# Cross attention of a Perceiver block: scores from split queries and keys, or from whole fp32 ones

## The chip, the cores and the metric

The kernel runs on one core of a Trainium2 chip. The metric is the device time of one execution in microseconds; before the change three runs took 711.10, 711.95 and 713.97, median 711.95. TensorE does the matmuls, VectorE, ScalarE and GpSimd the elementwise work, SyncE issues the transfers. Each engine works through its own list in order and waits on semaphores that the others raise.

## What is computed

A block of three parts, each added to a residual stream of 32 sequences of 32 rows and 256 columns: cross attention to a context of 257 rows per sequence, self attention with rotary embedding (16 heads of 64), and a mixture of experts (64 routed, 8 chosen, 2 shared). The change touches the first alone:

```python
x = x + xattn(layernorm(x), ctx_1024, wq, bq, wk, bk, wv, bv, wo, bo)

def xattn(x_q, x_kv, ...):                  # x_q (32, 32, 256), x_kv (32, 257, 256)
    q = split_heads(x_q @ wq.T + bq)        # 16 heads of 16
    k = split_heads(x_kv @ wk.T + bk)
    v = split_heads(x_kv @ wv.T + bv)
    scores = einsum('bhqd,bhkd->bhqk', q, k) / sqrt(16)
    out = einsum('bhqk,bhkd->bhqd', softmax(scores), v)
    return merge_heads(out) @ wo.T + bo
```

## The kernel before

Precision. Most matmuls have operands of type fp32r, which holds fewer bits than fp32. The kernel splits such an operand into a high part, rounded to that type, and a low part, the remainder, and adds the products of the parts. ScalarE writes the high part out of PSUM, VectorE subtracts it from PSUM and writes the remainder, GpSimd does the same for weights with two products.

The cross attention is a loop of 32 steps, one per sequence b. All 16 heads of a sequence are handled together in four groups g of four heads. A group's stationary operand is a block matrix: 4 heads x 32 queries in its 128 columns, and a query's 16 numbers only in the rows of its own head, zeros elsewhere (GpSimd makes it with a mask, `q_blocks`). The 64 rows of a group are half of the 128 rows of one of two query halves m. The keys of a group (tile `kT`, 258 columns: 256 keys, the last key, one column of padding) are stacked: the high parts in the 64 rows of the group, the low parts in the 64 other rows. The queries are stacked too: `queries_twice` on ScalarE copies the high query block into the other 64 rows, so one matmul on 128 rows multiplies the high queries by both parts of the keys, and a second one does so for the low queries (lines L1349, L1350). That is eight matmuls of 258 columns per step.

Order of work in one step, each engine by its own list:

- TensorE: scores of b (waits for keys, query blocks and their copies), mix of the probabilities of b-1 with the values (L1360), keys and values of b+1 (L1278 to L1280, the helper `parts`), transposes of the probabilities of b (L1374), transposes of the context of b+2 (L1315).
- VectorE: negative maxima of the scores (L888), low part of the context (L881), normalising b-2 (L930, four products), taking the own heads' sums of b-1 (L921), reciprocals and the part of the last key (L906, L909), the last key's column (L893), the low parts of the keys of b+1 (L897, four), one half of the copy of the transposed probabilities (L935).
- ScalarE: four exponentials (L605), the copies of the queries (L591), the high parts of the keys of b+1 (L584, four), the values (L596), the other half of the transposed probabilities (L611), the high part of the context of b+2 (L577).
- GpSimd: query blocks of b+1 (L401, four products) once the scores of b are done, then a piece of the self attention's weights is split (L407, L409); in the last eight steps also pieces of a bias (L448 to L456).
- SyncE: context two steps ahead, weights for GpSimd.

Values and context transposes use the same PSUM bank (`WORK`), so the context transposes wait for L596. Ahead of the loop VectorE makes the layer norm, the low parts of the queries (L876) and of all last keys (L976), and copies out the value rows of the last key (L979). The sync queue waits for that copy, stores it and loads it back broadcast, and only then goes on to the later context loads (L267).

The self attention (after about 330 us) already has matmuls of the form that the change brings here: `head_scores` (L1513) multiplies plain fp32 operands on 64 rows, alternating between the lower and the upper 64 partitions.

Of the kernel before, what the change touches and what calls it, by code (L numbers as in the profile page):

```python
# [50 lines left out]
def perceiver(nc, a, out):  # L51
    ctx = ExitStack()
    with ctx:
# [3 lines left out]
        def sem(name):  # L57
# [41 lines left out]
        q_hi = sb("q_hi", [P, KD, T], F32R, stack=x1)  # L99
        q_lo = sb("q_lo", [P, KD, T], F32R, stack=x1)  # L100
        headmask = sb("headmask", [P, HX // KD, S], stack=x1)
        cl = sb("cl", [B, D], stack=x1)
        clT_hi = sb("clT_hi", [P, KD, P], F32R, stack=x1)
        clT_lo = sb("clT_lo", [P, KD, P], F32R, stack=x1)
        kl = sb("kl", [P, NG, B], F32R, stack=x1)
# [7 lines left out]
        kT = sb("kT", [P, NG, SK + 1], F32R, stack=x1)  # L113
        v = [sb(f"v{i}", [P, KC, D], stack=x1) for i in range(2)]
        qd_hi = [sb(f"qd_hi{i}", [P, KD, HX // KD, S], F32R, stack=x1) for i in range(2)]
        qd_lo = [sb(f"qd_lo{i}", [P, KD, HX // KD, S], F32R, stack=x1) for i in range(2)]

        bva_hi, bva_lo = ([u[:].rearrange("p m h q -> p (m h q)").rearrange("p (j c) -> p j c", c=P),
                           w[:].rearrange("p k c -> p (k c)").rearrange("p (j c) -> p j c", c=P)]
                          for u, w in ((qd_hi[0], cT_hi), (qd_lo[0], cT_lo)))  # L120
# [88 lines left out]
        names += """wT_ps wT_hi_ready wT_lo_ready bcol_ps bcol_ready xT_ps xT_hi_ready xT_lo_ready q_ps q_hi_ready  # L209
            q_lo_ready qd_ready qs_ready xb_ready""".split()  # L210

        names += """clT_ps clT_hi_ready clT_lo_ready kl_ps kl_hi_ready kl_lo_ready vl_ps vl_ready vl_out vb_in""".split()

        names += """cT_ps cT_hi_ready cT_lo_ready k_ps k_hi_ready k_ready v_ps v_ready s_ps nmax_ready probs_ready pT_ps
# [28 lines left out]
        def f32(t):  # L243
            return t.bitcast(F32)
# [135 lines left out]
        def _(pool):  # L380
# [12 lines left out]
            pool.wait_ge(s["mask_ready"], 1)  # L393

            def q_blocks(b, par):
# [29 lines left out]
            pool.wait_ge(s["q_lo_ready"], 2)  # L425
# [3 lines left out]
            for r in range(4):  # L429
                if r == 1:  # L430
                    pool.wait_ge(s["q_lo_ready"], 4)
# [117 lines left out]
        def _(act):  # L549
# [19 lines left out]
            def queries_hi(u):  # L569
                act.wait_ge(s["q_ps"], u + 1)  # L570
                m, n = u % 2, u // 2
                nc.scalar.activation(q_hi[:, m, n * HT:(n + 1) * HT], ps[:, 4 + m], ACT.Identity,
                                     bias=bq[:, m:m + 1]).then_inc(s["q_hi_ready"], 1)
# [5 lines left out]
            def keys_hi(n):  # L579

                act.wait_ge(s["k_ps"], n + 1)
                for e in range(2):
                    for m in range(KD):
                        nc.scalar.activation(kT[HALF[e], 2 * m + e, 0:KC * P], ps[HALF[e], KB, m * KC * P:(m + 1) * KC * P], ACT.Identity,  # L584
                                             bias=bk[HALF[e], m:m + 1]).then_inc(s["k_hi_ready"], 1)

            def queries_twice(b, par):

                act.wait_ge(s["qd_ready"], b + 1)
                for e in range(2):  # L590
                    ins = nc.scalar.activation(qd_hi[par][HALF[1 - e]][:, :, e * HG:(e + 1) * HG], qd_hi[par][HALF[e]][:, :, e * HG:(e + 1) * HG], ACT.Copy)  # L591
                ins.then_inc(s["qs_ready"], 1)
# [20 lines left out]
            def step(b, par, first=False, last=False, ctx=True):  # L613
                softmax(b, par, first)
                if first:
                    queries_hi(2)
                    queries_hi(3)
                if not last:
                    queries_twice(b + 1, 1 - par)
                    keys_hi(b + 1)  # L620
# [23 lines left out]
            queries_hi(0)  # L644
            queries_hi(1)
# [5 lines left out]
            for e in range(2):  # L651
                for m in range(KD):
                    nc.scalar.activation(kl[HALF[e], 2 * m + e], ps[HALF[e], 3, m * B:(m + 1) * B], ACT.Identity,
                                         bias=bk[HALF[e], m:m + 1]).then_inc(s["kl_hi_ready"], 1)
            keys_hi(0)
# [3 lines left out]
            queries_twice(0, 0)  # L659
# [167 lines left out]
        def _(dve):  # L827
            nc.vector.memset(warm[:], 1.0).then_inc(s["warmed"], 1)
            nc.vector.memset(f32(kT[:]), 0.0)
# [890 lines left out]
```

## Time and profile before

| | before |
|---|---|
| median of 3 runs (lowest, highest) | 711.95 us (711.10, 713.97) |
| span of the profiled execution | 711.9 us |
| TensorE busy | 650.6 us, 91% |
| VectorE busy | 577.0 us, 81% |
| ScalarE busy | 392.8 us, 55% |
| GpSimd busy | 410.6 us, 58% |
| chain that ended last | TensorE 50%, VectorE 31%, issue 12% |

The span is the time from the first to the last instruction of one profiled execution; the profile gives no other time of it, and it lies at the median of the runs. Busy shares are means over three parts with different limits: cross attention to about 300 us, self attention to about 480 us, experts from there on. A matmul's row begins at its issue, and rows overlap since matmuls are pipelined; the spacing of the starts is what a matmul costs in a row of them. A fp32 matmul (not fp32r) leaves two records.

### The profile page before, as it was taken

How to read it: one execution, taken by the hardware profiler on the slowest of the kernel's cores; microseconds unless marked ns; L12 is line 12 of the kernel's file. 1: busy time of each engine (PE TensorE's matmuls, PEld its weight loads, DVE VectorE, ACT ScalarE, POOL GpSimd, SP SyncE). 2: the span in 40 equal slices, each digit the busy share in tenths (PEclk: the TensorE clock that was granted, in tenths of full speed). 3: DMA queues.
4: the chain of work that ended last, by engine and by line, in shares of the span. 5: the costliest groups of instructions: out<-in, count | busy, mean ns of one | idle time of the engine just before them, and what ended most of it. 6: DMA issues, size and time to landing. Idle time of an engine off the chain costs nothing.

```text
span 711.9 us, 13645 instructions
## 1 busy us (share of the span) xinstructions
PE 650.6 (91%) x4270; PEld 564.9 (79%) x4270; DVE 577.0 (81%) x1169; ACT 392.8 (55%) x880; POOL 410.6 (58%) x471
## 2 busy tenths in 40 slices
PE   6789999998898888987999998899999999999997
PEld 5688888888788777876888887788888888888885
DVE  7889999999999999888777779674767777776783
ACT  4676777777766666614444435646444444444441
POOL 2574555554446778333666666703777777777960
PEclk9999999999999999999999999988999999999999
DMA  5521111111111110010000000100296556555501
GB/s 186 167 57 54 48 44 44 44 44 50 46 57 46 44 37 1 1 46 29 1 1 1 0 0 16 45 1 16 61 229 155 133 144 149 145 137 133 141 22 59
DMA packets 38543, 46.88 MB, mean 66 GB/s; under 512 B 6810, under 2 KB 29940, under 8 KB 38260
## 3 DMA queue, kind: packets, MB, share of 16 engines
q1 hardware_dynamic: 38516, 46.54, 24.4%
q8 instruction: 14, 0.23, 0.1%
q14 instruction: 13, 0.11, 0.1%
HBM read 45.18 MB, written 1.34 MB: 65 GB/s over the span
## 4 chain that ended last, share of the span: by engine, by line
PE 50%; DVE 31%; issue 12%; ACT 3%; DMA 2%; DVEq 1%; SPq 1%
PE ps L1278 14%; PE ps L1279 13%; PE ps L1280 13%; DVE xn L930 10%; DVE kT L897 6%; PE ps L1349 2%; ACT sc L700 2%; PE ps L1503 2%; DVE osum L921 2%; PE ps L1513 1%; DVE nmax L888 1%; PE ps L1350 1%; DMA c_raw<-in_ctx 1%; DVE oT_lo L1062 1%; DVE lastpv L909 1%
## 5 line engine op out<-in xcount | busy, mean ns | idle before, releaser
L1208 DVE TENSOR_TENSOR h_lo<-hid,h_hi 128x512 fp32r<-128x512 f32 x80 | 72.5, 945 | 62.4 <-ACT h_hi L792 62.4
L495 POOL TENSOR_TENSOR w_hi<-w_raw,ones 128x256 fp32r<-128x256 f32 x80 | 76.2, 952 | 72.3 <-PE ps L1280 72.3
L401 POOL TENSOR_TENSOR qd_hi<-q_hi,headmask 128x256 fp32r<-128x256 f32 x64 | 45.1, 726 | 118.7 <-PE ps L1350 100.1
L792 ACT ACTIVATE h_hi<-hid 128x512 fp32r<-128x512 f32 x80 | 46.3, 624 | 81.0 <-PE ps L1280 78.6
L605 ACT ACTIVATE probs<-ps,nmax 128x257 f32<-128x257 f32 x128 | 59.0, 474 | 54.5 <-DVE nmax L888 54.5
L497 POOL TENSOR_TENSOR w_lo<-w_raw,w_hi 128x256 fp32r<-128x256 f32 x80 | 83.7, 1046 | 6.3
L930 DVE TENSOR_TENSOR xn<-osum,rsum 32x64 f32 (+1 forms) x128 | 73.5, 575 | 2.1
L483 POOL TENSOR_TENSOR rot<-rcos,rbias 128x512 f32<-128x512 f32 x28 | 36.0, 1285 | 68.0 <-DVE rcos L1021 68.0
L782 ACT ACTIVATE hid<-ps,hbias 128x512 f32<-128x512 f32 x80 | 54.9, 688 | 33.6 <-PE ps L1280 30.7
L1224 DVE TENSOR_TENSOR hid<-hid,cwb 128x512 f32<-128x512 f32 x64 | 71.9, 1160 | 0.8 <-ACT hid L782 0.6
L1278 PE MATMUL ps<-xT_hi,w_hi 128*128 128x512 f32 x160 | 64.1, 400 | 3.9 <-ACT sc L700 3.1
L1279 PE MATMUL ps<-xT_lo,w_hi 128*128 128x512 f32 x160 | 63.9, 399 | 0.0
L1280 PE MATMUL ps<-xT_hi,w_lo 128*128 128x512 f32 x160 | 63.6, 398 | 0.0
L1278 PE MATMUL ps<-h_hi,w_hi 128*128 128x512 f32 x160 | 63.1, 395 | 0.0
L1280 PE MATMUL ps<-h_hi,w_lo 128*128 128x512 f32 x160 | 63.1, 394 | 0.0
L1279 PE MATMUL ps<-h_lo,w_hi 128*128 128x512 f32 x160 | 63.0, 394 | 0.0
L1349 PE MATMUL ps<-kT,qd_hi 128*128 128x258 f32 x128 | 36.2, 313 | 27.8 <-DVE kT L897 24.8
L1360 PE MATMUL ps<-v,probsT 128*128 128x64 f32 x512 | 60.7, 272 | 0.7 <-ACT probsT L611 0.7
L1360 PEld LDWEIGHTS ps<-v,probsT 128*128 128x128 f32 x512 | 59.8, 191 | 0.9 <-ACT probsT L611 0.9
L584 ACT ACTIVATE kT<-ps,bcol 64x256 fp32r<-64x256 f32 x128 | 53.2, 464 | 9.1 <-PE ps L1280 8.3
L897 DVE SCALAR_TENSOR_TENSOR kT<-ps,bcol,kT 64x256 fp32r<-64x256 f32 x128 | 56.4, 480 | 2.1 <-ACT kT L584 1.1
L1349 PEld LDWEIGHTS ps<-kT,qd_hi 128*128 128x128 f32 x128 | 24.7, 193 | 35.0 <-DVE kT L897 31.7
(227 smaller groups left out, 1888.2 us busy)
## 6 DMA issues: line engine op xcount, KB each, us to landing
cwb<-cw_scratch SPq DMA_DIRECT2D x64, 256.0 KB, 3.9
c_raw<-in_ctx SPq DMA_DIRECT2D x32, 256.0 KB, 2.6
w_raw<-in_L_ffn_w SPq DMA_DIRECT2D x64, 128.0 KB, 3.4
wraw<-in_L_attn_qkv_w SPq DMA_DIRECT2D x24, 128.0 KB, 2.1
w_raw<-in_L_ffn_sw SPq DMA_DIRECT2D x16, 128.0 KB, 2.5
resid<-in_x SPq DMA_DIRECT2D x2, 512.0 KB, 3.9
vb<-vl_scratch SPq DMA_DIRECT2D x4, 256.0 KB, 4.9
w_raw<-in_L_attn_qkv_b SPq DMA_DIRECT2D x1, 1024.0 KB, 7.8
```

The lines of the kernel that those rows point to most:

```text
L495: nc.gpsimd.tensor_tensor(hi, raw, one, ALU.mult).then_inc(s["ffn_hi_ready"], 1)
L497: return nc.gpsimd.tensor_tensor(lo, raw, f32(hi), ALU.subtract)
L605: nc.scalar.activation(probs[:, g], ps[:, g, 0:SK], ACT.Exp, bias=nmax[:, g:g + 1], accum_out=sums[par][:, g:g + 1]).then_inc(s["probs_rea ...
L897: ins = nc.vector.scalar_tensor_tensor(kT[HALF[1 - e], 2 * m + e, 0:KC * P], ps[HALF[e], KB, m * KC * P:(m + 1) * KC * P], bk[HALF[e], m:m ...
L930: ins = nc.vector.tensor_tensor(dst, osum[par][hp], rsum[par][hp].unsqueeze(2).to_broadcast([S, NG, DX]), ALU.mult)
L1208: nc.vector.tensor_tensor(h_lo[par][:, cols], hid[par][:, cols], f32(h_hi[par][:, cols]), ALU.subtract)\
L1224: nc.vector.tensor_tensor(hid[par][:, cols], hid[par][:, cols], cwb[slot][:, cols], ALU.mult).then_inc(s["prod_ready"], 1)
L1278: nc.tensor.matmul(outp, wh, xh, start=first, stop=False)
L1279: nc.tensor.matmul(outp, wh, xl, start=False, stop=False)
L1280: return nc.tensor.matmul(outp, wl, xh, start=False, stop=last)
L1349: nc.tensor.matmul(ps[:, g, 0:SK + 1], qh, kT[:, g], start=True, stop=False)
L1360: ins = nc.tensor.matmul(ps[:, OB, g * GW:(g + 1) * GW], probsT[:, g, c], v[par][:, c, g * GW:(g + 1) * GW], start=c == 0, stop=c == KC - 1)
```

## The change

Queries and keys stay plain fp32. There are no low parts of queries, keys and last keys, no second copy of the query block; the keys of a pair of groups lie in one 128-partition tile, and each group's scores are one fp32 matmul on its own 64 rows. In one step eight matmuls become four, and they alternate between lower and upper half. The bias parts of a later stage get buffers of their own, as the query blocks are smaller now.

```diff
-        kT = sb("kT", [P, NG, SK + 1], F32R, stack=x1)
+        kT = sb("kT", [P, KD, SK + 1], stack=x1)
...
             def q_blocks(b, par):
-                for src, dst in ((q_hi, qd_hi[par]), (q_lo, qd_lo[par])):
-                    one = f32(src[:, :, bass.ds(b * S, S)])
-                    sl = [one[:, m] for m in range(KD)]
-                    for m in range(KD):
-                        ins = nc.gpsimd.tensor_tensor(dst[:, m], sl[m].unsqueeze(1).to_broadcast([P, HX // KD, S]),
-                                                      headmask[:], ALU.mult)
-                ins.then_inc(s["qd_ready"], 1)
+                nc.gpsimd.tensor_tensor(qd[par][:], q[:, :, bass.ds(b * S, S)].unsqueeze(2).to_broadcast([P, KD, HG, S]),
+                                        halfmask[:].unsqueeze(1).to_broadcast([P, KD, HG, S]), ALU.mult).then_inc(s["qd_ready"], 1)
...
-            def keys_hi(n):
+            def keys(n):
                 act.wait_ge(s["k_ps"], n + 1)
-                for e in range(2):
-                    for m in range(KD):
-                        nc.scalar.activation(kT[HALF[e], 2 * m + e, 0:KC * P], ps[HALF[e], KB, m * KC * P:(m + 1) * KC * P], ACT.Identity,
-                                             bias=bk[HALF[e], m:m + 1]).then_inc(s["k_hi_ready"], 1)
-
-            def queries_twice(b, par):
-                act.wait_ge(s["qd_ready"], b + 1)
-                for e in range(2):
-                    ins = nc.scalar.activation(qd_hi[par][HALF[1 - e]][:, :, e * HG:(e + 1) * HG], qd_hi[par][HALF[e]][:, :, e * HG:(e + 1) * HG], ACT.Copy)
-                ins.then_inc(s["qs_ready"], 1)
+                for m in range(KD):
+                    ins = nc.scalar.activation(kT[:, m, 0:KC * P], ps[:, KB, m * KC * P:(m + 1) * KC * P], ACT.Identity,
+                                               bias=bk[:, m:m + 1])
+                ins.then_inc(s["k_act"], 1)
...
-            def queries_lo(u):
-                m, n = u % 2, u // 2
-                dve.wait_ge(s["q_hi_ready"], u + 1)
-                nc.vector.scalar_tensor_tensor(q_lo[:, m, n * HT:(n + 1) * HT], ps[:, 4 + m], bq[:, m:m + 1],
-                                               f32(q_hi[:, m, n * HT:(n + 1) * HT]), ALU.add, ALU.subtract).then_inc(s["q_lo_ready"], 1)
...
-            def keys_lo(n):
-                nc.vector.tensor_copy(kT[:, :, SK - 1:SK], f32(kl[:, :, bass.ds(n, 1)]))
-                for e in range(2):
-                    dve.wait_ge(s["k_hi_ready"], n * 4 + (e + 1) * KD)
-                    for m in range(KD):
-                        ins = nc.vector.scalar_tensor_tensor(kT[HALF[1 - e], 2 * m + e, 0:KC * P], ps[HALF[e], KB, m * KC * P:(m + 1) * KC * P],
-                                                             bk[HALF[e], m:m + 1], f32(kT[HALF[e], 2 * m + e, 0:KC * P]), ALU.add, ALU.subtract)
-                ins.then_inc(s["k_ready"], 1)
+            def last_key(n):
+                dve.wait_ge(s["s_ps"], n * KD)
+                nc.vector.tensor_copy(kT[:, :, SK - 1:SK], kl[:, :, bass.ds(n, 1)]).then_inc(s["k_last"], 1)
...
             def scores(b, par):
-                pe.wait_ge(s["k_ready"], b + 1)
+                pe.wait_ge(s["k_act"], b + 1)
+                pe.wait_ge(s["k_last"], b + 1)
                 pe.wait_ge(s["qd_ready"], b + 1)
-                pe.wait_ge(s["qs_ready"], b + 1)
-                for g in range(NG):
-                    m, h = g // 2, (g % 2) * HG
-                    qh = qd_hi[par][:, m, h:h + HG].rearrange("p h q -> p (h q)")
-                    ql = qd_lo[par][:, m, h:h + HG].rearrange("p h q -> p (h q)")
-                    nc.tensor.matmul(ps[:, g, 0:SK + 1], qh, kT[:, g], start=True, stop=False)
-                    ins = nc.tensor.matmul(ps[:, g, 0:SK + 1], ql, kT[:, g], start=False, stop=True)
-                    if g % 2:
-                        ins.then_inc(s["s_ps"], 1)
+                for m in range(KD):
+                    for e in range(2):
+                        ins = nc.tensor.matmul(ps[:, 2 * m + e, 0:SK + 1], qd[par][HALF[e], m].rearrange("p h q -> p (h q)"),
+                                               kT[HALF[e], m], start=True, stop=True)
+                    ins.then_inc(s["s_ps"], 1)
```

How the lists change, at three places. First VectorE in one whole step of the loop, from the maxima (`nmax`) to the copy of transposed probabilities, before:

```order
L888 TENSOR_REDUCE nmax<-ps 128x2 x2
L881 TENSOR_TENSOR cT_lo<-ps,cT_hi 128x512
L930 TENSOR_TENSOR xn<-osum,rsum 32x4x16 x4
L921 TENSOR_TENSOR osum<-ps,lastpv 32x64 x4
L906 RECIPROCAL rsum<-sums 128x4
L909 TENSOR_TENSOR lastpv<-vb,probs 128x64
L893 CAST kT<-kl 128x4
L897 SCALAR_TENSOR_TENSOR kT<-ps,bcol,kT 64x256 x4
L935 COPY probsT<-ps 128x512
```

The same step of VectorE in the changed kernel (its own line numbers):

```order
L868 TENSOR_REDUCE nmax<-ps 128x2 x2
L861 TENSOR_TENSOR cT_lo<-ps,cT_hi 128x512
L905 TENSOR_TENSOR xn<-osum,rsum 32x4x16 x4
L896 TENSOR_TENSOR osum<-ps,lastpv 32x64 x4
L881 RECIPROCAL rsum<-sums 128x4
L884 TENSOR_TENSOR lastpv<-vb,probs 128x64
L874 COPY kT<-kl 128x2
L910 COPY probsT<-ps 128x512
```

The four remainders of the keys are gone; what TensorE waits for from this list is now the copy of the last key (`kT<-kl`), and the rest keeps its order.

Second ScalarE in one step, from the exponentials (`probs`) to the high part of the context, before:

```order
L605 ACTIVATE probs,sums<-ps,nmax 128x257 x4
L591 ACTIVATE qd_hi<-qd_hi 64x2x128 x2
L584 ACTIVATE kT<-ps,bcol 64x256 x4
L596 ACTIVATE v<-ps 128x512
L611 ACTIVATE probsT<-ps 128x512
L577 ACTIVATE cT_hi<-ps 128x512
```

And in the changed kernel:

```order
L594 ACTIVATE probs,sums<-ps,nmax 128x257 x4
L579 ACTIVATE kT<-ps,bcol 128x256 x2
L585 ACTIVATE v<-ps 128x512
L600 ACTIVATE probsT<-ps 128x512
L573 ACTIVATE cT_hi<-ps 128x512
```

The copies of the queries are gone, and ahead of the values (`v`) stand two copies of keys on 128 partitions in place of four on 64.

Third TensorE, from the transposes of the probabilities to the mix (`v,probsT`), before (the pair L1349, L1350 stands four times in a row):

```order
L1374 MATMUL ps<-ident,probs 128x128 x8
L1312 ISA
L1315 MATMUL ps<-ident,c_raw 128x128 x4
L1349 MATMUL ps<-kT,qd_hi 128x258
L1350 MATMUL ps<-kT,qd_lo 128x258
```

And in the changed kernel:

```order
L1338 MATMUL ps<-ident,probs 128x128 x8
L1280 ISA
L1283 MATMUL ps<-ident,c_raw 128x128 x4
L1314 MATMUL ps<-kT,qd 128x258 x4
L1324 MATMUL ps<-v,probsT 128x64 x8
```

Four score matmuls stand where eight stood, between the same neighbours.

## Rows read from the trace of the kernel before

**Rows 1.** Busy time (instructions) of each engine in a stretch, granted clock, DMA
```profile
53.10:220.70 167.60, 150.91 (x1200) 139.94 (x1200) 160.06 (x381) 124.26 (x340) 84.67 (x120) 1.00 0.15 47
```

**Rows 2.** TensorE's timeline (start us, us): first score matmul of steps 2 and 32
```profile
36.85 0.36 PE L1349 MATMUL ps<-kT,qd_hi 128*128 128x258 f32 x1
...
291.11 0.39 PE L1349 MATMUL ps<-kT,qd_hi 128*128 128x258 f32 x1 [0.41 <-DVE kT L897]
```

**Rows 3.** VectorE's timeline in one step of the loop
```profile
204.84 1.29 DVE L888 TENSOR_REDUCE nmax<-ps 128x2 f32<-128x514 f32 x2
...
206.89 2.41 DVE L930 TENSOR_TENSOR xn<-osum,rsum 32x64 f32 x4
209.33 0.92 DVE L921 TENSOR_TENSOR osum<-ps,lastpv 32x64 f32<-32x64 f32 x4
...
210.49 0.16 DVE L893 CAST kT<-kl 128x4 fp32r x1
210.67 1.78 DVE L897 SCALAR_TENSOR_TENSOR kT<-ps,bcol,kT 64x256 fp32r<-64x256 f32 x4
212.48 0.69 DVE L935 COPY probsT<-ps 128x512 f32<-128x512 f32 x1
```

**Rows 4.** TensorE's timeline in the same step; in brackets idle time and who ended it
```profile
204.06 0.39 PE L1349 MATMUL ps<-kT,qd_hi 128*128 128x258 f32 x1 [0.76 <-DVE kT L897]
...
205.13 1.89 PE L1360 MATMUL ps<-v,probsT 128*128 128x64 f32 x16
206.91 0.39 PE L1278 MATMUL ps<-cT_hi,wT_hi 128*128 128x256 f32 x1
...
209.88 1.09 PE L1374 MATMUL ps<-ident,probs 128*128 128x128 f32 x8
211.00 0.66 PE L1315 MATMUL ps<-ident,c_raw 128*128 128x128 f32 x4
212.50 0.39 PE L1349 MATMUL ps<-kT,qd_hi 128*128 128x258 f32 x1 [0.85 <-DVE kT L897]
```

**Rows 5.** VectorE's timeline, the four normalising products in a late step
```profile
259.64 2.87 DVE L930 TENSOR_TENSOR xn<-osum,rsum 32x64 f32<-32x64 f32 x4
```

**Rows 6.** ScalarE's timeline in the step of rows 3
```profile
208.64 1.69 ACT L584 ACTIVATE kT<-ps,bcol 64x256 fp32r<-64x256 f32 x4 [0.27 <-PE ps L1280]
210.35 0.60 ACT L596 ACTIVATE v<-ps 128x512 f32<-128x512 f32 x1
```

**Rows 7.** TensorE's timeline around the self attention's scores, and their first two records
```profile
346.54 0.40 PE L1278 MATMUL ps<-wqkv_hi,xtT_hi 128*128 128x512 f32 x1
...
347.01 0.40 PE L1280 MATMUL ps<-wqkv_hi,xtT_lo 128*128 128x512 f32 x1
347.33 2.06 PE L1513 MATMUL ps<-qkT 64*128 64x128 f32 x32
349.32 1.97 PE L1523 MATMUL ps<-pTd,va 128*64 128x128 f32 x32
351.22 0.50 PE L1278 MATMUL ps<-wqkv_hi,xtT_hi 128*128 128x512 f32 x1
351.55 0.40 PE L1279 MATMUL ps<-wqkv_lo,xtT_hi 128*128 128x512 f32 x1
...
347.33 0.38 PE L1513 MATMUL ps<-qkT 64*128 64x128 f32 x2
```

**Rows 8.** By source line: records, duration ns least/median/most, first and last start
```profile
L1513 PE MATMUL ps<-qkT x256: 272/272/373, 330.9 to 455.6; 64*128 64x128 f32 x128
L1350 PE MATMUL ps<-kT,qd_lo x128: 278/281/419, 25.4 to 292.0; 128*128 128x258 f32 x128
```

**Rows 9.** Ahead of the loop: VectorE's timeline, and one piece of the waiting chain
```profile
14.90 1.40 DVE L876 SCALAR_TENSOR_TENSOR q_lo<-ps,bcol,q_hi 128x512 fp32r<-128x512 f32 x2
20.36 0.86 DVE L976 SCALAR_TENSOR_TENSOR kl<-ps,bcol,kl 64x32 fp32r<-64x32 f32 x4
...
28.69 7.64 DMA c_raw<-in_ctx
```

More of the change, by code:

```diff
@@ L110, in perceiver @@
         cT_lo = sb("cT_lo", [P, KD, KC * P], F32R, stack=x1)
-        kT = sb("kT", [P, NG, SK + 1], F32R, stack=x1)
+        kT = sb("kT", [P, KD, SK + 1], stack=x1)
         v = [sb(f"v{i}", [P, KC, D], stack=x1) for i in range(2)]
[L115 to L120, printed above, removed]
+        qd = [sb(f"qd{i}", [P, KD, HG, S], stack=x1) for i in range(2)]
+        bva_rest = [sb(f"bva_rest{i}", [P, 4, P], F32R, stack=x1) for i in range(2)]
+        bva_hi, bva_lo = ([u, w[:].rearrange("p k c -> p (k c)").rearrange("p (j c) -> p j c", c=P)]
+                          for u, w in ((bva_rest[0][:], cT_hi), (bva_rest[1][:], cT_lo)))
         nmax = sb("nmax", [P, NG], stack=x1)
@@ L207, in perceiver @@
         names += """norm_step std_ready xn_ready""".split()
[L209 to L214, printed above, removed]
+        names += """wT_ps wT_hi_ready wT_lo_ready bcol_ps bcol_ready xT_ps xT_hi_ready xT_lo_ready q_ps
+            q_ready qd_ready halfmask_ready xb_ready""".split()
+        names += """clT_ps clT_hi_ready clT_lo_ready kl_ps kl_ready vl_ps vl_ready vl_out vb_in""".split()
+        names += """cT_ps cT_hi_ready cT_lo_ready k_ps k_act k_last v_ps v_ready s_ps nmax_ready probs_ready pT_ps
             pT_act pT_dve lastpv_ready o_ps o_taken o_scaled""".split()
@@ L567, in weight_hi, with queries @@
                 nc.scalar.activation(wT_hi[:, w].rearrange("p k o -> p (k o)"), ps[:, W_BANK[w]], ACT.Copy).then_inc(s["wT_hi_ready"], 1)
-            def queries_hi(u):
+            def queries(u):
                 act.wait_ge(s["q_ps"], u + 1)
                 m, n = u % 2, u // 2
-                nc.scalar.activation(q_hi[:, m, n * HT:(n + 1) * HT], ps[:, 4 + m], ACT.Identity,
-                                     bias=bq[:, m:m + 1]).then_inc(s["q_hi_ready"], 1)
+                nc.scalar.activation(q[:, m, n * HT:(n + 1) * HT], ps[:, 4 + m], ACT.Identity,
+                                     bias=bq[:, m:m + 1]).then_inc(s["q_ready"], 1)
             def ctx_hi(n):
@@ L615, in step @@
                 if first:
-                    queries_hi(2)
-                    queries_hi(3)
+                    queries(2)
+                    queries(3)
                 if not last:
-                    queries_twice(b + 1, 1 - par)
-                    keys_hi(b + 1)
+                    keys(b + 1)
                     values(b + 1, 1 - par)
@@ L643, in _ @@
             act.wait_ge(s["bcol_ready"], 1)
-            queries_hi(0)
-            queries_hi(1)
+            queries(0)
+            queries(1)
             norm_std(TT // 2, TT)
@@ L650, in _ @@
             act.wait_ge(s["k_zero"], 1)
-            for e in range(2):
-                for m in range(KD):
-                    nc.scalar.activation(kl[HALF[e], 2 * m + e], ps[HALF[e], 3, m * B:(m + 1) * B], ACT.Identity,
-                                         bias=bk[HALF[e], m:m + 1]).then_inc(s["kl_hi_ready"], 1)
-            keys_hi(0)
+            for m in range(KD):
+                ins = nc.scalar.activation(kl[:, m], ps[:, 3, m * B:(m + 1) * B], ACT.Identity, bias=bk[:, m:m + 1])
+            ins.then_inc(s["kl_ready"], 1)
+            keys(0)
             values(0, 0)
```

38 lines of the change are left out of this document (15 added, 23 removed).

## The prediction

> **What bounds the kernel now.** I read the stages first. In the cross attention the window over twenty of its 32 steps shows VectorE busy 160.06 of 167.60 us and TensorE 150.91, at a granted clock of 1.00 [rows 1]. The steps follow each other at (291.11 - 36.85) / 30 = 8.475 us between the score matmuls of the second step and of the last one [rows 2]. Then I read one step engine by engine. On VectorE the eight pieces of a step (maxima 1.29, the remainder of the context up to 206.89, four normalising products 2.41, four sums 0.92, two small ones, the last key 0.16, four remainders of the keys 1.78, a copy 0.69) stand end to end from 204.84 to 213.17, where the next step's maxima are due [rows 3]. On TensorE the same step has one hole, 0.85 us in front of the score matmuls at 212.50, and the profile puts it down to VectorE's line L897, the remainders of the keys, which end at 212.45 [rows 3, 4]. So the loop is a circle: remainders of the keys, scores, maxima, the rest of VectorE's work, remainders of the next keys. VectorE sets the period, and TensorE is 0.85 us behind it.
>
> **The change, part by part.**
>
> *VectorE.* The four L897 per step go (1.78 us), and with them the hole on TensorE. What TensorE then awaits of VectorE is the copy of the last key. The path from the first maxima to the end of that copy is 210.65 - 204.84 = 5.81 us [rows 3]. If the maxima start 0.78 us after the first score matmul, as now (204.06 to 204.84), the next scores could start 0.78 + 5.81 + 0.04 = 6.63 us after this step's. The worst row of the four products, with GpSimd busy all through, is 2.87 in place of 2.41 [rows 5]; that makes it 7.09. The new wait of VectorE ahead of that copy is for scores whose maxima it has already taken, so nothing stands behind it.
>
> *TensorE, without the hole.* From the row of one step [rows 4]: scores 1.07 (204.06 to 205.13), the mix of the step before 1.78 (to 206.91), keys and values 2.97 (to 209.88), the transposes of the probabilities and the wait behind them 1.12 (to 211.00), the four context transposes. Those are spaced 0.11, so 0.44. Sum 7.38. Three things move it.
>
> First, the wait inside the 1.12. The context transposes share a bank with the values and wait for ScalarE's copy of them, which stands behind four copies of keys (208.64 + 1.69) and ends at 210.95 [rows 6]. Two copies of the full 128 partitions take half, 0.85, so the keys are out at 209.49. The values, whose last matmul starts 0.12 ahead of the 209.88 and whose reader follows about 0.32 later, are ready at 210.08 and copied by 210.68. The eight transposes at 0.11 end their issue at 210.76. The wait of 0.24 is gone: -0.24. ScalarE also loses the two copies of queries; nothing waits for it elsewhere in the step.
>
> Second, the scores. The rows of the self attention have this very form: fp32 matmuls on 64 rows, alternating halves. Its 16 matmuls give 32 records (two for each) between 347.33 and 349.32, so 62 ns a record, and the first two start together (one row, two records, 0.38 long in all) [rows 7]. Records run in pairs, one per half, a pair each 0.125 us at 128 columns. A record of 128 columns lasts 272 ns, about as long as one of today's split matmuls of 258 columns, 281 [rows 8]: it streams as if each column took two turns. So a record of 258 columns should keep the pace of a split matmul of 512, which is 0.235 (346.54 to 347.01 is two of them) [rows 7]. Eight records in four pairs: 4 x 0.235 = 0.94. To this comes the change between whole array and halves: the last whole matmul starts at 347.01 and the halves at 347.33, 0.32 where its pace is 0.235; and back, 351.22 to 351.55 is 0.33 where the pace is 0.235 [rows 7]. I take 0.10 at the start of a group after a change and 0.10 at its end, so 1.14 from the first score to the mix, against 1.07: +0.07.
>
> Third, around it: 0.09 ahead of the first score, which today's hole covers and tomorrow's full engine doesn't, and 0.10 for the mix's first weights, which can't be fetched early: +0.19.
>
> The Trainium skill (TensorEngine Tiling (Array Packing), Key Properties) states that changing the tiling mode drains TensorE; this speaks against the change, and the 0.32 and 0.33 in rows 7 agree with it. Were there no such drain, the sum would be 0.3 us a step smaller.
>
> Sum: 7.38 - 0.24 + 0.07 + 0.19 = 7.40 us. That is over the 6.63 (7.09) of VectorE's path, so TensorE becomes the bound and VectorE gets slack.
>
> Bounds for the one thing that no row shows, a 64-row fp32 record with 258 columns. From below: it keeps the 0.12 of a split matmul with 258 columns, the nearest row in columns; the scores are then 4 x 0.12 + 0.2 = 0.68. From above: no pairing, eight records of 0.235 one after another, 1.88 + 0.2 = 2.08. I take 1.14, since the self attention's rows share form, rows and alternation, and differ in columns alone.
>
> *GpSimd.* One product per step in place of four, begun as now when the scores are done. What may gain by it is VectorE's four normalising products, 2.41 or 2.87 us by how long GpSimd runs beside them [rows 3, 5]. Since VectorE has slack I count nothing. Were VectorE still the bound, it would be worth at most 2.41 - 0.92 = 1.5 us a step, if they became as quick as the four sums of the same shape [rows 3].
>
> *Before the loop.* VectorE loses two remainders of queries (1.40) and four of the last keys (0.86), both ahead of the value row of the last key [rows 9]. That row's store is what the sync queue waits for, and behind it stands the context load that lands last before the second step (28.69, 7.64 us) [rows 9]. Bounds: 0 if that load is paced by the transfers beside it, 2.26 if all of it comes through. I take 2.0, because the load's issue moves with the queue.
>
> *Elsewhere.* One GpSimd sum for the mask, and other buffers for the bias of the values: off the path. Stages after 330 us have the same instructions.
>
> Total: 30 x (8.475 - 7.40) = 32.3, plus 2.0: 34.3 us. The profiled execution's span is 711.9, equal to the median of the runs, 711.95, so nothing around it is to be added. 711.9 - 34.3 = 677.6, so **678 us**.
>
> **The rivals.**
>
> *A record costs one turn per column.* Scores 0.68, step 6.94, still over VectorE's 6.63: 30 x 0.46 = 14 us better, 664. For it: the 62 ns a record may be bounded by weights instead of columns. Against: the 272 ns.
>
> *Changing the tiling costs more than 0.1 on each side*, because here it happens every 7 us between transposes, scores and mix: another 0.2 on each of two changes, step 7.8, 690. For it: no row has whole transposes right ahead of halves. Against: both kinds of change that rows 7 show agree on about 0.1.
>
> *No pairing.* The long streams of one half block the other, scores 2.08, step 8.34: 30 x 0.135 + 2 = 6, so 706. Against: the two records of one start. The Trainium skill (FP8 and Floating Point Precision, TensorE Precision Notes) counts four passes through the array for true fp32. By that alone, four matmuls of four passes are twice today's eight of one, and only pairing brings them back to today's.
>
> *Slower.* No pairing, and no weights loaded behind a running record: each of eight records pays 0.235 and the 0.10 of a first one, 2.70 + 0.1 = 2.80, step 9.06. TensorE then is the bound by more than VectorE ever was: 30 x 0.585 = 17.6 less 2.0, 727. It decides from a step of 8.54 on, that is from scores of 2.28 us. For it: each matmul leaves two records, both on the same 64 rows [rows 7]. Against: in the self attention 32 records go at 62 ns, which leaves no room for it.
>
> **How the numbers follow.** Forecast 0.62 (its own range 672 to 688), one turn 0.10, dearer changes 0.14, no pairing 0.08, slower 0.06. A measurement of this kernel tells about 0.5% from no change, 3.6 us. The first three are faster; 706 is near that bound, so I split it, 0.04 faster and 0.04 same. Faster 0.90, same 0.04, slower 0.06. The range goes from 664 to 702, which leaves out the last two cases and the edges of the others, under 0.2.
>
> **What would show it.** Right: in the new profile the steps are 7.2 to 7.6 us apart; the scores' eight records stand in four pairs about 0.235 apart; TensorE has no hole ahead of them, or one under 0.15 us; VectorE idles ahead of its maxima by 0.3 to 1 us; the context transposes follow those of the probabilities without a wait; the second step's scores start near 34.8. Wrong: the records follow singly or 0.12 apart (the bounds); TensorE waits for VectorE's last key or ScalarE's keys (then the bound has not moved); the steps after the loop differ.

## The result and the profile after

| | before | after |
|---|---|---|
| median of 4 runs (lowest, highest) | 711.89 us (711.10, 713.97) | 677.37 us (672.90, 682.40) |
| span of the profiled execution | 711.9 us | 673.0 us |
| its score matmuls of the second step start at | 36.85 | 34.64 |
| from there to those of the last step, 30 steps | 254.26 | 222.50 |
| from there to the end | 420.84 | 415.90 |
| TensorE, VectorE busy | 650.6, 577.0 us | 639.9, 488.7 us |
| ScalarE, GpSimd busy | 392.8, 410.6 us | 337.4, 347.0 us |

The ratio is 0.950, with a 95% interval of 0.947 to 0.953: faster by 34.5 us between the medians, where 34 had been forecast (678). The spans differ by 38.9: 31.8 of it in the loop, 2.2 ahead of it, and 4.9 behind it. Behind the loop the instructions are the same. What differs there is TensorE's granted clock, 1.00 in the mean after and 0.98 before, and with it TensorE's busy time, 394.8 against 400.7 us. The same kernel run again (experiment 5) takes 421.3 us there at 0.98, so these 4.9 us are not the change's.

The page's first part gives busy time, share of the span and instructions, its fourth the chain that ended last:

```profile
PE 639.9 (95%) x4270; PEld 551.6 (82%) x4270; DVE 488.7 (73%) x1033; ACT 337.4 (50%) x750; POOL 347.0 (52%) x376
...
PE 79%; DVE 11%; ACT 4%; DMA 2%; issue 2%; SPq 1%; DVEq 0%; ACTq 0%
```

VectorE had 31% of that chain and has 11%; TensorE went from 50% to 79%. The loop shows why. These are two stretches of it (busy time and instructions of TensorE, its weight loads, VectorE, ScalarE, GpSimd, then granted clock and DMA): from the second step's scores to the third's, and the 29 steps after that:

```profile
34.64:45.07 10.43, 10.43 (x61) 9.44 (x61) 3.92 (x11) 4.33 (x13) 3.49 (x5) 0.67 0.12 38
45.07:257.14 212.07, 212.07 (x1737) 193.96 (x1737) 156.93 (x435) 129.82 (x377) 81.91 (x113) 1.00 0.17 49
```

From 45.07 on TensorE is busy for all of the 212.07 us, at 7.31 us a step, and VectorE for 156.93. Where VectorE was the fuller one [rows 1], TensorE has no hole left. The step ahead of that took 10.43, with the granted clock at 0.67 in the mean, so at the lower of its two levels (1.2 in place of 2.4 GHz) for a good part of it; this had not been forecast.

One step of TensorE, the one that answers to [rows 4] (start us, us from the first start to the last end):

```profile
177.19 1.14 PE L1314 MATMUL ps<-kT,qd 64*128 64x258 f32 x8
178.26 2.00 PE L1324 MATMUL ps<-v,probsT 128*128 128x64 f32 x16
...
180.07 0.36 PE L1246 MATMUL ps<-cT_hi,wT_hi 128*128 128x256 f32 x1
...
183.03 1.04 PE L1338 MATMUL ps<-ident,probs 128*128 128x128 f32 x8
183.96 0.65 PE L1283 MATMUL ps<-ident,c_raw 128*128 128x128 f32 x4
184.54 0.71 PE L1314 MATMUL ps<-kT,qd 64*128 64x258 f32 x4
```

No row carries a bracket: the hole ahead of the scores is gone. (A wait of a quarter of a microsecond need not leave a bracket on TensorE's rows, as they overlap; the third experiment has one.) And VectorE in the same step, to be read beside [rows 3]:

```profile
177.93 1.29 DVE L868 TENSOR_REDUCE nmax<-ps 128x2 f32<-128x514 f32 x2 [0.89 <-PE ps L1314]
179.14 0.68 DVE L861 TENSOR_TENSOR cT_lo<-ps,cT_hi 128x512 fp32r<-128x512 f32 x1
179.85 1.36 DVE L905 TENSOR_TENSOR xn<-osum,rsum 32x64 f32 x4
181.24 0.93 DVE L896 TENSOR_TENSOR osum<-ps,lastpv 32x64 f32<-32x64 f32 x4
...
182.41 0.16 DVE L874 COPY kT<-kl 128x2 f32 x1
183.66 0.69 DVE L910 COPY probsT<-ps 128x512 f32<-128x512 f32 x1 [1.10 <-PE ps L1338]
```

Now VectorE waits for TensorE twice, 0.89 us ahead of the maxima and 1.10 ahead of the copy. The last key is out at 182.57, two microseconds before the next scores at 184.54. The circle through VectorE is open, and TensorE's own list sets the period. VectorE has far less slack at another place: the keys also need its low part of the context (`cT_lo`), which ends at 179.82, and they start at 180.07, so 0.25 us later.

### The profile page after: what moved, and what is told of

Its sections match the earlier page's. It is cut to its first block, busy times and chain, and to the rows that moved or that the text cites. A ratio compares the mean times of both kernels' runs of the same rounds, so it can differ in the third digit from the quotient of the medians.

```text
span 673.0 us, 13218 instructions
## 1 busy us (share of the span) xinstructions
PE 639.9 (95%) x4270; PEld 551.6 (82%) x4270; DVE 488.7 (73%) x1033; ACT 337.4 (50%) x750; POOL 347.0 (52%) x376
## 4 chain that ended last, share of the span: by engine, by line
PE 79%; DVE 11%; ACT 4%; DMA 2%; issue 2%; SPq 1%; DVEq 0%; ACTq 0%
PE ps L1246 19%; PE ps L1247 18%; PE ps L1248 18%; PE ps L1324 9%; PE ps L1314 5%; PE ps L1338 4%; PE ps L1283 2%; ACT sc L686 2%; PE ps L1476 1%; PE ps L1466 1%; DMA c_raw<-in_ctx 1%; DVE rsin L994 1%; DVE rcos L989 1%; DMA w_raw<-in_L_xattn_wq 1%; DVE pTd L1024 1%
## 5 line engine op out<-in xcount | busy, mean ns | idle before, releaser
L398 POOL TENSOR_TENSOR qd<-q,halfmask 128x256 f32<-128x256 f32 x32 | 23.2, 725 | 149.6 <-PE ps L1314 131.0
L1324 PEld LDWEIGHTS ps<-v,probsT 128*128 128x128 f32 x512 | 61.2, 196 | 11.6 <-issue 10.4
L1324 PE MATMUL ps<-v,probsT 128*128 128x64 f32 x512 | 65.6, 283 | 0.7 <-ACT probsT L600 0.7
L868 DVE TENSOR_REDUCE nmax<-ps 128x2 f32<-128x514 f32 x64 | 41.4, 688 | 31.0 <-PE ps L1314 31.0
L905 DVE TENSOR_TENSOR xn<-osum,rsum 32x64 f32 (+1 forms) x128 | 50.1, 391 | 2.0
L579 ACT ACTIVATE kT<-ps,bcol 128x256 f32<-128x256 f32 x64 | 26.9, 472 | 39.6 <-PE ps L1248 39.6
L910 DVE COPY probsT<-ps 128x512 f32<-128x512 f32 x32 | 22.1, 691 | 26.8 <-PE ps L1338 26.1
L1246 PE MATMUL ps<-wqkv_hi,xtT_hi 128*128 128x512 f32 x96 | 39.5, 411 | 0.8 <-DVE rsin L994 0.8
```

The source lines that it names most:

```text
L905: ins = nc.vector.tensor_tensor(dst, osum[par][hp], rsum[par][hp].unsqueeze(2).to_broadcast([S, NG, DX]), ALU.mult)
L1246: nc.tensor.matmul(outp, wh, xh, start=first, stop=False)
L1324: ins = nc.tensor.matmul(ps[:, OB, g * GW:(g + 1) * GW], probsT[:, g, c], v[par][:, c, g * GW:(g + 1) * GW], start=c == 0, stop=c == KC - 1)
```

## The experiments

The first theory: the time came from VectorE's four remainders, since with them the step ends on VectorE; with them gone TensorE's list is the step, and the new scores cost TensorE no more than the old because the two halves of the array (its lower and its upper 64 rows) work side by side. The rivals: that the gain lies in the scores' form itself, or that something else that was relieved (GpSimd's products, ScalarE's copies) brought it. The first four kernels were run on one chip with the kernel before (median 711.25 of 7 runs), the other four on another (713.34 of 11).

**1. The kernel before without the remainders.** VectorE leaves the keys' low parts out, so the scores are computed without them; TensorE waits for ScalarE's high parts in their place. All else is as before, split matmuls and GpSimd's four products too.

```diff
 def keys_lo(n):
-    nc.vector.tensor_copy(kT[:, :, SK - 1:SK], f32(kl[:, :, bass.ds(n, 1)]))
-    for e in range(2):
-        ... four scalar_tensor_tensor ...
-    ins.then_inc(s["k_ready"], 1)
+    nc.vector.tensor_copy(kT[:, :, SK - 1:SK], f32(kl[:, :, bass.ds(n, 1)])).then_inc(s["k_ready"], 1)
 def scores(b, par):
     pe.wait_ge(s["k_ready"], b + 1)
+    pe.wait_ge(s["k_hi_ready"], (b + 1) * NG)
```

> The kernel before with VectorE's four key remainders per step taken out and nothing else; the low parts of the keys are left out of the scores. Theory (VectorE set the period, TensorE's own list is the next bound at about 7.4 us): steps 7.3 to 7.5 us apart in place of 8.475, no hole of TensorE ahead of the scores, and since nothing ahead of the loop changes, 711.9 - 30 x 1.07 = 680 us. Rival (the gain of the change came from the fp32 scores on TensorE or from GpSimd's fewer products): steps stay above 8.0 us, 700 us or more.

Measured: 684.86 us (682.59 to 688.29), ratio 0.964 (0.959 to 0.970). The mean of 19 steps is 7.44 us, and of the seven late ones, in which GpSimd also makes pieces of a bias, 7.53. (The step behind these has no context to transpose and is left out here and below.) TensorE in one step and at the start of the next:

```profile
179.22 0.36 PE L1344 MATMUL ps<-kT,qd_hi 128*128 128x258 f32 x1
...
180.26 1.89 PE L1355 MATMUL ps<-v,probsT 128*128 128x64 f32 x16
181.96 0.36 PE L1272 MATMUL ps<-cT_hi,wT_hi 128*128 128x256 f32 x1
...
184.93 1.03 PE L1369 MATMUL ps<-ident,probs 128*128 128x128 f32 x8
186.12 0.65 PE L1309 MATMUL ps<-ident,c_raw 128*128 128x128 f32 x4 [0.16 <-ACT v L596]
186.53 0.36 PE L1344 MATMUL ps<-kT,qd_hi 128*128 128x258 f32 x1
```

The hole of 0.85 us ahead of the scores [rows 4] is gone with nothing else altered. What is left of waiting is 0.16 us for ScalarE's values, and in every other step the scores start 0.34 behind the last transpose in place of 0.03, for which the profile names no engine. This edit alone brings 26 us of the 34.5. The first half of the theory held. The time came out 5 us over what was expected; the step from the second scores to the third took 8.31 us in this profile, at a granted clock of 0.86.

This run also shows what the old scores cost TensorE when it need not wait: 2.74 us from the first score to the keys (181.96 - 179.22), and 0.03 from the last transpose to the first score (186.50 to 186.53). In the changed kernel it is 2.88 (180.07 - 177.19) and 0.20. So the second half of the theory holds only nearly: the new form is dearer for TensorE itself by 0.3 us a step, and what it gains, it gains by what it spares the other engines.

**2. The changed kernel with the remainders put back**, written to a tile that nobody reads, while the scores stay plain fp32 in halves.

```diff
+krest = sb("krest", [P, KD, KC * P], F32R, stack=x1)
...
 def last_key(n):
     dve.wait_ge(s["s_ps"], n * KD)
-    nc.vector.tensor_copy(kT[:, :, SK - 1:SK], kl[:, :, bass.ds(n, 1)]).then_inc(s["k_last"], 1)
+    nc.vector.tensor_copy(kT[:, :, SK - 1:SK], kl[:, :, bass.ds(n, 1)])
+    dve.wait_ge(s["k_act"], n + 1)
+    for e in range(2):
+        for m in range(KD):
+            ins = nc.vector.scalar_tensor_tensor(krest[HALF[1 - e], m], ps[HALF[e], KB, m * KC * P:(m + 1) * KC * P],
+                                                 bk[HALF[e], m:m + 1], kT[HALF[e], m, 0:KC * P], ALU.add, ALU.subtract)
+    ins.then_inc(s["k_last"], 1)
```

> The changed kernel with four products of the old remainders' shape put back on VectorE per step, behind the copy of the last key and ahead of the signal for TensorE; their results are not used. Theory (TensorE bound; in the changed kernel VectorE's last key is out 5.4 us after the first score and TensorE comes for it at 7.3): 1.78 us more end at about 7.25, so the steps stay at 7.3 to 7.5 us, and only the late steps, in which GpSimd slows the normalising products to 2.3 us, go to about 8.1: 673 + 7 x 0.8 = 679 us. Rival (the remainders by themselves were the gain): steps return to 8.4 us everywhere, 705 us.

Measured: 693.78 us (690.60 to 696.52), ratio 0.975 (0.970 to 0.980). The 7.50 us of the earlier steps are as expected, the seven late steps are not: 8.96 in the mean, and the time missed by 15 us. VectorE in a late step, and TensorE at its end:

```profile
237.98 1.29 DVE L869 TENSOR_REDUCE nmax<-ps 128x2 f32<-128x514 f32 x2
239.30 0.69 DVE L862 TENSOR_TENSOR cT_lo<-ps,cT_hi 128x512 fp32r<-128x512 f32 x1
240.03 2.95 DVE L912 TENSOR_TENSOR xn<-osum,rsum 32x64 f32<-32x64 f32 x4
...
244.35 1.78 DVE L879 SCALAR_TENSOR_TENSOR krest<-ps,bcol,kT 64x256 fp32r<-64x256 f32 x4
...
246.23 1.11 PE L1321 MATMUL ps<-kT,qd 64*128 64x258 f32 x7 [1.15 <-issue]
```

VectorE stands end to end again, the remainders end at 246.13, and the scores start at 246.23 after 1.15 us of idle TensorE. The profile names "issue" there, but the end of the remainders just before is what they had to wait for. In an earlier step of this run the four products take 1.41 in place of 2.95:

```profile
182.84 1.41 DVE L912 TENSOR_TENSOR xn<-osum,rsum 32x64 f32 x4
```

So the change relieved VectorE twice, and the second relief does not come from the remainders: in the first experiment, which lacks them but keeps GpSimd's four products, VectorE's four still take 2.30. With the remainders in place and GpSimd doing one product a step, VectorE would just about keep up in 20 steps (7.50 against 7.33) and not in the late ones. Seven steps of 8.96 - 7.31 and twenty of 0.17 make 15 us, and the run is 16 over the changed kernel.

**3. The halves in turn: lower, lower, upper, upper.** The theory here was that only the alternation in TensorE's list brings the pairs about.

```diff
-for m in range(KD):
-    for e in range(2):
+for e in range(2):
+    for m in range(KD):
         ins = nc.tensor.matmul(ps[:, 2 * m + e, 0:SK + 1], qd[par][HALF[e], m]..., kT[HALF[e], m], start=True, stop=True)
-    ins.then_inc(s["s_ps"], 1)
+        if e:
+            ins.then_inc(s["s_ps"], 1)
```

> The changed kernel with the four score matmuls in another order: both of the lower half, then both of the upper half. Theory (records of the two halves run in pairs, and only the alternation makes pairs): eight records one after another, at 0.22 us each, 1.9 to 2.0 us from the first score to the mix in place of 1.07, steps 8.1 to 8.2 us, 673 + 30 x 0.88 = 699 us; if one record at the turn still finds a partner, 0.2 us less a step, 693. Rival (a record of this form is simply cheap, in whatever order): steps 7.3 us, 673.

Measured: 689.41 us (685.60 to 690.24), ratio 0.968 (0.963 to 0.974), steps of 7.58, the seven late ones of 7.87. That theory fell: 0.25 us a step, not 0.8. TensorE's records of the scores in one step:

```profile
180.67 1.35 PE L1314 MATMUL ps<-kT,qd 64*128 64x258 f32 x8
181.95 1.22 PE L1325 MATMUL ps<-v,probsT 128*128 128x64 f32 x9
```

The eight starts are 0, 0.213, 0.321, 0.535, 0.539, 0.752, 0.760 and 0.974 us after the first. The trace raises the semaphore of the upper half at the fourth and at the last of them, so they read as two rows of four: lower 0, 0.321, 0.539, 0.760, upper 0.213, 0.535, 0.752, 0.974. The upper half's first matmul, third in the list, starts before the lower half's second, at 0.213 against 0.539. In every other step, the next one among them, the halves even start 0.013 apart, and from the first score to the mix it is 1.08, as with alternation (1.07). So the halves run side by side whatever the order.

What the order costs is a wait for VectorE. That next step:

```profile
188.29 1.15 PE L1314 MATMUL ps<-kT,qd 64*128 64x258 f32 x8
...
189.49 1.29 DVE L868 TENSOR_REDUCE nmax<-ps 128x2 f32<-128x514 f32 x2 [1.37 <-PE ps L1314]
190.69 0.68 DVE L861 TENSOR_TENSOR cT_lo<-ps,cT_hi 128x512 fp32r<-128x512 f32 x1
...
191.43 0.19 PEld L1246 LDWEIGHTS ps<-cT_hi,wT_hi 128*128 128x128 f32 x1 [0.20 <-DVE cT_lo L861]
```

The signal for the first maxima comes with the third matmul in place of the second, so the maxima start 1.20 after the first score, where in the changed kernel they start 0.74 after it. The low part of the context behind them ends at 191.37, and the keys start at 191.43: the 0.25 us of slack that VectorE had there are used up. Scores and mix take 3.14 in every one of these steps against 2.88, whether the halves start together (1.08 and 2.06) or 0.21 apart (1.28 and 1.86). The late steps lose 0.56 each, as there TensorE also waits for VectorE's sums (L896).

**4. Whole rows: one fp32 matmul per group on all 128 rows**, against query blocks with zeros in the other half. GpSimd makes two products in place of one for it.

```diff
-qd = [sb(f"qd{i}", [P, KD, HG, S], stack=x1) for i in range(2)]
+qd = [sb(f"qd{i}", [P, KD, HX // KD, S], stack=x1) for i in range(2)]
...
-ins = nc.tensor.matmul(ps[:, 2 * m + e, 0:SK + 1], qd[par][HALF[e], m]..., kT[HALF[e], m], start=True, stop=True)
+ins = nc.tensor.matmul(ps[:, 2 * m + e, 0:SK + 1], qd[par][:, m, e * HG:(e + 1) * HG]..., kT[:, m], start=True, stop=True)
```

> The changed kernel with the scores as fp32 matmuls on all 128 rows: a query block of 128 rows with zeros in the other half, made by two GpSimd products, so no change between whole array and halves, and no pairs. Theory: eight records at 0.22 us plus 0.1 for the first, 1.86 us from the first score to the mix, but about 0.3 us a step of changes between tilings saved: steps 7.9 us, 673 + 30 x 0.6 = 691 us. Rival (changing the tiling costs nothing): steps 8.15 us, the same as with the halves in turn, 698.

Measured: 692.39 us (690.61 to 693.06), ratio 0.973 (0.969 to 0.978), steps of 7.86. The scores, and the first mix matmul behind them:

```profile
184.77 1.98 PE L1318 MATMUL ps<-kT,qd 128*128 128x258 f32 x8
186.59 0.78 PE L1328 MATMUL ps<-v,probsT 128*128 128x64 f32 x6
```

The same eight records now follow singly, about 0.218 apart, and take 1.82 to the mix. In the changed kernel two start together:

```profile
177.19 0.49 PE L1314 MATMUL ps<-kT,qd 64*128 64x258 f32 x2
```

The pairing is real: 1.82 against 1.07 in this step, 1.75 in every other one, 0.53 in the mean of the whole step. The price of the change of tiling (from matmuls on the whole array to matmuls on halves and back) falls out too: the last record of the whole rows starts 0.218 ahead of the mix, and the mix's first two records are 0.056 apart; behind the halves it is 0.306 and 0.160. Both together are 0.19 us a step for going back. Going in costs little: the first score starts 0.20 behind the last transpose in both kernels in steps like the one shown, and with whole rows 0.11 in every other step, so 0 or 0.09.

**5. The changed kernel once more**, as the partner of the three below.

> The changed kernel once more, as the base of this call. Steps 7.3 us from the fourth on, second to third step over 10 us where TensorE's clock is granted at half, the time between 671 and 683 us by how long the clock is low in a run. If the spread comes from the clock, time and mean granted clock of the runs lie on a line; if it comes from transfers, they don't.

Measured: 677.76 us (672.49 to 682.19), ratio 0.949 (0.945 to 0.953), steps of 7.33. Here the step from the second scores to the third took 7.28, not 10.43.

**6. Four copies of the keys by ScalarE**, on 64 partitions each as before the change, where it makes two on 128.

```diff
-for m in range(KD):
-    ins = nc.scalar.activation(kT[:, m, 0:KC * P], ps[:, KB, m * KC * P:(m + 1) * KC * P], ACT.Identity, bias=bk[:, m:m + 1])
+for e in range(2):
+    for m in range(KD):
+        ins = nc.scalar.activation(kT[HALF[e], m, 0:KC * P], ps[HALF[e], KB, m * KC * P:(m + 1) * KC * P],
+                                   ACT.Identity, bias=bk[HALF[e], m:m + 1])
```

> The changed kernel with the keys copied by four ScalarE instructions of 64 partitions in place of two of 128. Theory (the wait of the context transposes for ScalarE's copy of the values went because the keys ahead of it became shorter): the keys end 0.85 us later, the values' copy 0.25, the context transposes wait 0.15 to 0.2 us, steps 7.5, plus 5 us. Rival (that wait has other causes): steps 7.3, no difference.

Measured: 685.64 us (682.49 to 689.20), ratio 0.960 (0.958 to 0.963), steps of 7.60. ScalarE and TensorE in one step:

```profile
187.92 1.68 ACT L580 ACTIVATE kT<-ps,bcol 64x256 f32<-64x256 f32 x4 [1.18 <-PE ps L1249]
189.62 0.60 ACT L586 ACTIVATE v<-ps 128x512 f32<-128x512 f32 x1
...
189.16 1.04 PE L1339 MATMUL ps<-ident,probs 128*128 128x128 f32 x8
190.35 0.65 PE L1284 MATMUL ps<-ident,c_raw 128*128 128x128 f32 x4
190.93 0.49 PE L1315 MATMUL ps<-kT,qd 64*128 64x258 f32 x2
```

The values are out at 190.22, and the context transposes start at 190.35, 1.19 behind the first transpose of the probabilities; without the edit it is 0.93. That is 0.26 in this step; the next has 1.11 where the changed kernel has 0.87, so 0.24. The rest of the 0.27 a step comes from every other step, in which the upper half of the scores starts 0.20 after the lower and the mix 0.09 later for it. Thirty steps of 0.27 are 8.1, the medians differ by 7.9, where 5 had been expected. ScalarE's copies are a part of the gain of their own.

**7. The hole ahead of the second step filled.** In the profile of the changed kernel TensorE waits there for a context load, and the slow step follows:

```profile
34.09 0.63 PE L1283 MATMUL ps<-ident,c_raw 128*128 128x128 f32 x4 [2.85 <-DMA c_raw<-in_ctx]
34.64 1.78 PE L1314 MATMUL ps<-kT,qd 64*128 64x258 f32 x8
```

```diff
 if ctx and not last:
     pe.wait_ge(s["v_ready"], b + 2)
+    if first:
+        for _ in range(24):
+            nc.tensor.transpose(ps[:, WORK, 0:P], ident[:], ident[:])
     ctx_t(par, pair)
```

> The changed kernel with 24 transposes of the identity put into TensorE's hole ahead of the third sequence's context transposes (2.85 us of waiting for a transfer); their result is overwritten. Theory (the half clock of the third step follows from that hole): from second to third step 7.3 to 7.6 us in place of 10.4, minus 3 us. Rival (the clock falls there for another reason): 10.4 as before, no difference.

Measured: 677.64 us (675.08 to 678.84), ratio 0.949 (0.947 to 0.952). The step behind the filled hole takes 7.27 us in its profile, at a granted clock of 1.00:

```profile
35.00:42.40 7.40, 7.40 (x64) 6.73 (x62) 4.42 (x11) 4.39 (x13) 3.54 (x5) 1.00 0.18 56
```

The median gained nothing over experiment 5. A lower clock behind the hole stands in the profiles of the changed kernel and of experiments 1, 2, 3, 4 and 6 (steps of 8.3 to 11.9 us). It does not in that of experiment 5, nor in that of the kernel before, whose hole is 2.36 us, nor in the two kernels without the hole. So the hole seems to invite it, but not always, and what it costs in one place does not show in the whole time. This is left open.

**8. The next context load ahead of the row of the last key.** The same hole attacked at its cause, the queue. The load that TensorE waits for goes ahead of the store; the one after it moves too, but stays behind the broadcast:

```diff
+sp.wait_ge(s["cT_ps"], 1)
+load_ctx(2, 0)
 sp.wait_ge(s["vl_ready"], 1)
 ... store and broadcast of the last key's values ...
+sp.wait_ge(s["cT_ps"], 2)
+load_ctx(3, 1)
 sp.dma_start(rope_cos[:], a["rope_cos"]).then_inc(s["rope_in"], 16)
```

The loads of the same number further down are left out (the first four steps of the queue's loop are written out).

> The changed kernel with the loads of the third and fourth sequence's context issued ahead of the store and the broadcast loads of the last key's values, not behind them. Theory (that load ends the wait ahead of the second step, and the hole also costs the clock): the second step's scores at about 32 us in place of 34.6, bounded then by the broadcast values, and no low clock behind it: minus 2.5 to minus 5.5 us. Rival (the transfers share the queue's rate, the broadcast values come later by as much): second step's scores at 34 us or later, no difference in the time.

Measured: 670.72 us (668.27 to 674.71), ratio 0.940 (0.937 to 0.943): it beats both kernels, by 7.0 us over the changed one on the same chip. The sync queue and TensorE ahead of the loop, first of the changed kernel, then of this one:

```profile
20.00 0.72 SPq L286 DMA_DIRECT2D vl_scratch<-vl  x1
...
26.26 0.36 SPq L266 DMA_DIRECT2D c_raw<-in_ctx  x1
```

```profile
15.42 0.33 SPq L266 DMA_DIRECT2D c_raw<-in_ctx  x1
19.42 0.72 SPq L288 DMA_DIRECT2D vl_scratch<-vl  x1
...
31.06 1.14 PE L1320 MATMUL ps<-kT,qd 64*128 64x258 f32 x8
```

The load is issued at 15.42 in place of 26.26, the hole is gone, and the second step's scores start at 31.06 in place of 34.64. That is 3.6 of the 7.0 us. At like granted clock (0.986 and 0.987 in the profiled executions, 673.03 and 676.98) the two differ by 4.0, within the 2.5 to 5.5 expected. The runs of this kernel had mean clocks of 0.986 to 0.997, those of experiment 5 of 0.979 to 0.995; so far as the time follows the clock (last section), the other 3 are in that. Whether the clock was higher because the hole is gone, these runs don't show.

## What the prediction had right and what not, point by point

*What bounds the step.* VectorE's remainders did, and experiments 1 and 2 show it from both sides. TensorE became the bound, as forecast.

*TensorE's list.* The terms beside the rows (all in us; the last row of the table runs to the next first score):

| | [rows 4] | predicted | after |
|---|---|---|---|
| scores, first to mix | 1.07 | 1.14 | 1.07 |
| mix | 1.78 | 1.88 | 1.81 |
| keys and values | 2.97 | 2.97 | 2.96 |
| transposes of the probabilities | 1.12 | 0.88 | 0.93 |
| context transposes and what follows | 1.50 | 0.53 | 0.58 |
| step | 8.44 | 7.40 | 7.35 |

Two terms were 0.07 too large and two 0.05 too small. The step that failed for the scores is the pace of their pairs: it was borrowed from split matmuls with 512 columns, 0.235, and is 0.218. For the mix, the 0.10 for its first weights came (0.160 between its first two records, where the kernel before has 0.055), but the 1.78 it was added to was not all TensorE's own: it held a wait of 0.09 for VectorE's low part of the context, which ends at 206.86, with the keys at 206.91 [rows 4]. From the mix's last record to the keys it was 0.172 and is 0.085. The context transposes were taken as 0.11 apart; the first two are 0.16 apart in both kernels.

The change of tiling was put at 0.10 at each end of the scores, 0.09 ahead of them and 0.10 in the mix; experiment 4 has 0.19 on the way back and 0 or 0.09 on the way in. (The Trainium skill, TensorEngine Tiling (Array Packing), Key Properties, has TensorE drain when the tiling mode changes; the trace agrees on the way back, with those 0.19, and on the way in shows 0.09 in every other step.) The wait for ScalarE's values went, as forecast: 0.24 was said, and experiment 6 has 0.24 to 0.26.

*VectorE.* The path to the last key was mis-sized: 6.63 predicted, and 182.57 - 177.19 = 5.38 in the profile. VectorE's four products fell from 2.41 [rows 3] to 1.36, as GpSimd runs less beside them. The prediction had counted nothing for it because VectorE has slack, and in the time nothing of it shows. But it was no small thing: experiment 2 lives on it in its first 20 steps. What happens there can be read from single products:

```profile
179.20 0.73 POOL L403 TENSOR_TENSOR wqkv_hi<-wraw,ones 128x256 f32 x1
180.10 0.80 POOL L405 TENSOR_TENSOR wqkv_lo<-wraw,wqkv_hi 128x256 f32 x1 [0.17 <-POOL wqkv_hi L403]
...
179.85 0.22 DVE L905 TENSOR_TENSOR xn<-osum,rsum 32x64 f32 x1
...
180.31 0.67 DVE L905 TENSOR_TENSOR xn<-osum,rsum 32x64 f32 x1
```

The first product starts when GpSimd is all but done with `wqkv_hi` (179.93) and takes 0.22. The third starts inside `wqkv_lo` and ends at 180.98, just behind GpSimd's 180.90, after 0.67. In the late steps three of four do so, and the four take 2.30. The sums of L896, which read PSUM, stay at 0.93 (0.92 in [rows 3]). The Trainium skill (SBUF — State Buffer, Who interferes with whom) says that a VectorE instruction with two inputs in SBUF contends with a GpSimd instruction that reads SBUF, that the later one is held for the whole of the other, and that one SBUF input does not contend; these 0.22, 0.67 and 0.93 agree.

*Ahead of the loop.* 2.0 predicted, 2.2 measured (36.85 to 34.64; 34.66 in experiment 5). The load is issued after the store and the broadcast, as said, and experiment 8 confirms the chain by breaking it.

*The whole.* In the profile of experiment 5, whose granted clock is 1.00 all through the loop, the loop gives 35.0 us (254.26 less 219.29), against 32.3 predicted: 7.31 a step in place of 7.40. In the first profile the slow step of 10.43 takes 3 of that back. The prediction had no such term. Nor had it the 1.8 us that lie around a span: the profiled execution of the changed kernel took 674.77 with a span of 673.0, and the one before, with 711.9, would by the same 1.8 be 713.7. That equality of span and median, on which it argued that nothing was to be added, was chance. And "the same" for the stages behind the loop holds for the instructions, not for the time: 415.90 here at a granted clock of 1.00, 421.3 in experiment 5 and 420.84 before, both at 0.98. These misses are of 2 to 5 us each and partly offset one another; that the sum lies within 1 us of the median owes something to that, so the closeness is in part luck.

*The rivals.* One turn per column would have shown records 0.12 apart; they are 0.218. No pairing is what experiment 4 shows, with scores of 1.82 (2.08 had been priced) and still a gain, as the whole rows leave VectorE relieved. The slower rival needed scores of 2.28. Dearer changes of tiling would have shown steps of 7.8; they are 7.33.

## What to carry to other kernels

Where two engines have nearly the same work per step, ask of an edit what it takes from the engine that ends last, and then read the other engine's own list as the new step: its spacing of starts gave 7.40 for 7.33. Plain fp32 on half the rows in pairs cost TensorE 0.3 us a step more here than two split matmuls on all rows, and paid by sparing the splitting on every other engine. Look at every place where the tight engine needs something of the other one: VectorE had two microseconds of slack at the last key and a quarter of one at the context's low part, and a mere change of order used that up. Once the loop is tight, look at the queue ahead of it: the cheapest 4 us here came from issuing the load that TensorE waited for eleven microseconds earlier.

## What the runs showed of the hardware

The two halves of the array take matmuls from TensorE's list in parallel even when all of one half stand ahead of the other: in experiment 3 the upper half's first record starts 0.013 or up to 0.21 us after the lower half's, and never behind the lower half's second matmul. Records of one half, or of whole rows, follow at 0.218.

The same kernel varies by 10 us, and in step with the granted clock: the six runs of experiment 5 go from 672.49 at a mean of 0.995 to 682.19 at 0.979, on a line of about 5.8 us for each 0.01. Over the eleven runs of the kernel before beside it, whose TensorE often waits, it is about 3 us for 0.01 (711.45 to 714.65). A kernel that is tight on TensorE pays the lower clock nearly in full (0.01 of its 677 us would be 6.8), and differences under 4 us between such kernels are read at like clock.
